# Row numbers of the first 128 tiles made from the sorted keys in SBUF, in a graph attention kernel

**Profiler page.** How to read it: one execution, slowest core, us unless ns; L and a number is a source line. 1 busy time by engine, 2 the same in 40 slices (tenths; PEclk the granted TensorE clock), 3 DMA queues, 4 the chain that set the end, 5 groups by cost and what they waited for, 6 DMA issues and landing times. The chain is left out here.

```text
span 3476.0 us, 35242 instructions
## 1 busy us (share of the span) xinstructions
PE 2002.0 (58%) x8007; PEld 1189.8 (34%) x8008; DVE 2561.7 (74%) x6020; ACT 160.3 (5%) x434; POOL 1893.0 (54%) x1960
## 2 busy tenths in 40 slices
PE   1221113555666555556566666655556146999999
PEld 1211101122332222223232232222223124888887
DVE  9999987777777777777877777777777355555554
ACT  0000002000000000000000000000000000000000
POOL 1410057777777777777777777777772763300000
PEclk6555555877778877777777778877777567999999
DMA  2100021111111111111111111111110116855544
GB/s 94 41 0 0 0 59 37 29 30 29 31 32 30 31 30 30 30 30 30 30 30 31 30 31 31 30 30 30 30 25 7 28 23 165 221 220 230 229 192 192
DMA packets 108045, 211.27 MB, mean 61 GB/s; under 512 B 60979, under 2 KB 64115, under 8 KB 95311
## 3 DMA queue, kind: packets, MB, share of 16 engines
q0 software_dynamic: 62016, 65.49, 12.8%
q1 hardware_dynamic: 44024, 127.19, 9.5%
q10 hardware_dynamic: 1808, 16.64, 1.3%
HBM read 94.65 MB, written 113.16 MB: 60 GB/s over the span
## 5 line engine op out<-in xcount | busy, mean ns | idle before, releaser
L1364 POOL DMA_INDIRECT layer_fetched<-table,layer_rows_now x1792 | 1734.0, 968 | 613.8 <-issue 545.5
L1422 PE MATMUL layer_ps_sum<-layer_onehot,layer_fetched 128*65 128x256 f32 (+1 forms) x3584 | 1172.8, 436 | 342.1 <-DVE layer_onehot L1586 281.7
L1586 DVE SCALAR_TENSOR_TENSOR layer_onehot<-layer_ps_weights,layer_places_now,layer_weights_now 128x256 f32<-128x256 f32 (+1 forms) x1792 | 827.3, 464 | 34.8 <-issue 33.7
L1422 PEld LDWEIGHTS layer_ps_sum<-layer_onehot,layer_fetched 128*65 128x65 f32 x3584 | 436.9, 153 | 955.8 <-DVE layer_onehot L1586 904.7
L1568 DVE TENSOR_TENSOR graph_acc<-graph_acc,layer_ps_sum 65x256 f32 (+1 forms) x1792 | 718.1, 401 | 49.9 <-PE layer_ps_sum L1422 29.5
L1817 DVE TENSOR_TENSOR dense_results<-dense_ps,dense_fc_b 128x500 f32<-128x500 f32 x400 | 271.4, 679 | 252.8 <-PE dense_ps L1872 252.8
L1872 PE MATMUL dense_ps<-dense_w_high,dense_x_low 128*128 128x500 f32 x800 | 312.8, 391 | 0.7 <-DVE dense_x_low L1804 0.7
L1872 PE MATMUL dense_ps<-dense_w_low,dense_x_high 128*128 128x500 f32 x800 | 312.0, 390 | 0.0
L1872 PE MATMUL dense_ps<-dense_w_high,dense_x_high 128*128 128x500 f32 x800 | 311.9, 390 | 0.0
L1401 PE MATMUL layer_ps_scores<-all_ident,layer_fetched 128*64 128x128 f32 (+1 forms) x112 | 29.5, 413 | 344.1 <-DMA layer_fetched<-table,layer_rows_now 344.1
L1498 DVE TENSOR_TENSOR layer_own_loop<-layer_ps_scores,graph_marks 64x256 f32<-64x256 f32 (+1 forms) x30 | 11.9, 398 | 251.9 <-PE layer_ps_scores L1401 251.9
(11 more groups left out here) (325 smaller groups left out, 1882.5 us busy)
## 6 DMA issues: line engine op xcount, KB each, us to landing
out<-dense_results SPq DMA_DIRECT2D x80, 1250.0 KB, 4.4
layer_fetched<-table,layer_rows_now POOLq DMA_INDIRECT x1792, 2.5
dense_raw<-in_L_rec_fc_w ACTq DMA_DIRECT2D x4, 2500.0 KB, 12.6
dense_fc_b<-in_L_rec_fc_b ACTq DMA_DIRECT2D x5, 1250.0 KB, 13.3
table<-sort_table SPq DMA_DIRECT2D x1, 3369.1 KB
table<-update_rows_now SPq DMA_DIRECT2D x24, 134.0 KB, 2.9
sort_nodes<-in_L_rec_service_emb SPq DMA_DIRECT2D x1, 3125.0 KB
sort_table<-in_L_rec_service_emb SPq DMA_DIRECT2D x1, 3125.0 KB
```

The costliest lines, as they stand in the source:

```text
L1364: nc.gpsimd.indirect_dma_start(fetched[:, r, :], None, table, bass.IndirectOffsetOnAxis(ap=rows_now[:, r:r + 1], axis=0)).then_inc(landed[ ...
L1422: nc.tensor.matmul(ps_sum[r % SLOTS][0:LOADS, 0:heads * P], fetched[:, half * rows + r, 0:LOADS], onehot[:, r % SLOTS].rearrange("p h c -> ...
L1586: v.scalar_tensor_tensor(out=onehot[:, r % SLOTS, :, :], in0=lane_close.unsqueeze(1).to_broadcast([P, heads, P]), scalar=places_now[:, r:r ...
```

**Timings so far.**

| what | us |
|---|---|
| median of 3 runs | 3478.76 (3477.21 to 3479.38) |
| profiled execution, its own time | 3477.79 |
| its span in the trace | 3476.0 |
| VectorE busy | 2561.7 (74%) |
| TensorE busy, matmuls | 2002.0 (58%) |
| GpSimd busy | 1893.0 (54%) |
| ScalarE busy | 160.3 (5%) |

**Task.**

```python
N = service_emb.shape[0]
loops = jnp.arange(N)
src = jnp.concatenate([edge_index[0], loops])
dst = jnp.concatenate([edge_index[1], loops])
user_vec = user_emb[user_idx]
g = gat_conv(service_emb, src, dst, W1, att_src1, att_dst1, b1, heads=2)
g = jax.nn.elu(g)
g = gat_conv(g, src, dst, W2, att_src2, att_dst2, b2, heads=1)
ctx = g[context_idx]
x = jnp.concatenate([user_vec, ctx.reshape(ctx.shape[0], -1)], axis=1)
return x @ fc_w + fc_b

# gat_conv: softmax over the edges that enter a node, and a weighted sum
h = (x @ W).reshape(N, heads, Fout)
e = leaky_relu(einsum(h, att_src)[src] + einsum(h, att_dst)[dst], 0.2)
ex = exp(e - segment_max(e, dst)[dst])
alpha = ex / (segment_sum(ex, dst)[dst] + 1e-16)
out = segment_sum(h[src] * alpha[:, :, None], dst) + bias
```

**Patch.** At the end of the sort block TensorE transposes the first 8 partitions of the sorted keys, in 16 pieces of 128 columns, and VectorE makes the 128 x 128 row numbers from them with eight operations. They go to `rows_now`, which is now allocated ahead of the sort. In layer one GpSimd raises `rows_copied` by itself. The indexing stage handles all 14 blocks in one pass, with one load of keys, and no longer transposes and copies the row numbers of block 0.

```diff
@@ weights_and_sort
+        tiles_per = COLS // P
+        first_parts = 2 * ROWS // tiles_per
...
+            pe.wait_ge(sorted_keys, 1)
+            for c in range(tiles_per):
+                last = nc.tensor.transpose(turned[:, c * first_parts:(c + 1) * first_parts],
+                                           key_a[0:first_parts, c * P:(c + 1) * P], ident[0:first_parts, 0:first_parts])
+            last.then_inc(first_turned, 1)
...
             dve.sem_inc(sorted_keys, 1)
+            first_key, field, node, edge, loop, own = (key_b[:, n * P:(n + 1) * P] for n in range(6))
+            dve.wait_ge(first_turned, 1)
+            mine.then(v.tensor_copy(first_key.rearrange("e (p c) -> e c p", c=tiles_per),
+                                    turned[:, 0:P].rearrange("e (c p) -> e c p", p=first_parts)))
+            mine.did(v.tensor_scalar(field.bitcast(I32), first_key.bitcast(I32), 1, FIELD,
+                                     ALU.logical_shift_right, ALU.bitwise_and))
+            mine.did(v.tensor_scalar(node.bitcast(I32), first_key.bitcast(I32), NODE_AT, FIELD,
+                                     ALU.logical_shift_right, ALU.bitwise_and))
+            mine.settle()
+            mine.did(v.tensor_copy(edge, field.bitcast(I32)))
+            mine.did(v.tensor_copy(own, node.bitcast(I32)))
+            mine.settle()
+            mine.then(v.tensor_scalar(loop, edge, 0.0, None, ALU.is_equal))
+            mine.then(v.scalar_tensor_tensor(out=own, in0=own, scalar=1.0, in1=loop, op0=ALU.add, op1=ALU.mult))
+            mine.then(v.scalar_tensor_tensor(out=keep["rows_now"][:, :], in0=edge, scalar=-1.0, in1=own,
+                                             op0=ALU.add, op1=ALU.add))
@@ index_tiles
-    parts = [(0, 1), (1, BLOCKS)]
+    parts = [(0, BLOCKS)]
...
-                nc.tensor.transpose(to[:, 0:P], row[:, b, :], keep["ident"][:, :])
+                if b:
+                    nc.tensor.transpose(to[:, 0:P], row[:, b, :], keep["ident"][:, :])
...
-                if b == 0:
-                    v.tensor_copy(rows_now[:, :], of[:, 0:P]).then_inc(rows_copied, 2)
-                else:
+                if b:
                     v.tensor_copy(keep["rows"][:, cols], of[:, 0:P])
@@ sum_messages
-        rows_now = m.sbuf("rows_now", [P, 2 * rows], I32)
+        rows_now = keep["rows_now"][:, 0:2 * rows]
...
             if meanwhile:
+                pool.sem_inc(rows_copied, 2)
                 meanwhile["gpsimd"](pool)
```

More of the change, by code:

```diff
@@ L199, in weights_and_sort @@
         sorted_keys = m.sem("sorted_keys")
+        first_turned = m.sem("first_turned")
         stored = m.sem("stored")
@@ L555, in _, with index_tiles @@
             dve.sem_inc(sorted_keys, 1)
-def index_tiles(nc, dram, keep, m, scratch, ps_free, rows_now, rows_copied):
-    parts = [(0, 1), (1, BLOCKS)]
+            first_key, field, node, edge, loop, own = (key_b[:, n * P:(n + 1) * P] for n in range(6))
[14 more added lines that the diff above has]
+                                             op0=ALU.add, op1=ALU.add))
+def index_tiles(nc, dram, keep, m, scratch, ps_free):
+    parts = [(0, BLOCKS)]
     at = [6 * COLS]
@@ L1313, in sum_messages @@
         added = m.sem("added")
-        meanwhile = meanwhile(m, ps_sum, rows_now, rows_copied, added) if meanwhile else {}
+        meanwhile = meanwhile(m, ps_sum, added) if meanwhile else {}
         pairs = always // 2
@@ L1925, in program @@
             keep |= {
-                "rows": m.sbuf("rows", [P, TILES], I32),
+                "rows": m.sbuf("rows", [P, TILES], I32), "rows_now": m.sbuf("rows_now", [P, 2 * ROWS], I32),
                 "places": m.sbuf("places", [P, TILES]),
@@ L1943, in program, with meanwhile @@
             update = node_updates(nc, dram, keep, Mem(nc, graph, "update"), acc)
-            def meanwhile(inner, ps_free, rows_now, rows_copied, added):
+            def meanwhile(inner, ps_free, added):
                 def clear(dve, lo, hi):
                     nc.vector.memset(flat[0:LOADS, lo:hi], 0.0).then_inc(added, 2 if lo == 0 else 1)
-                index = index_tiles(nc, dram, keep, inner, flat, ps_free, rows_now, rows_copied)
+                index = index_tiles(nc, dram, keep, inner, flat, ps_free)
                 choose = choose_granules(nc, dram, keep, inner, flat, ps_free, index["marked"], clear)
```

**Effect.** About level: a run takes 0.14% less time than it did.

| | us |
|---|---|
| median of 22 executions, changed | 3473.68 (3472.35 to 3477.29) |
| median of 22 executions, before, same chip | 3479.45 (3474.83 to 3481.31) |
| ratio, changed to before | 0.9986, 95% interval 0.998 to 0.9992 |
| profiled execution of the changed kernel, its own time | 3477.29 |

The kernel is 0.14% faster: 4.9 us by the ratio (2.8 to 7.0 by its interval), 5.8 us by the two medians. The two profiled executions lie only 0.5 us apart (3477.79 and 3477.29). So their spans say nothing of the gain, and the traces are read here step by step.

What follows compares the result with a forecast made beforehand. GpSimd was taken to bound the kernel from the sort's end to layer one's end. 6.7 us saved, less 0.8 and less 0.3, gave minus 5.6 us: 3473.2 us, range 3471.0 to 3475.8.

Steps and rivals of the forecast that it cites:

- The main cause: From sort end through layer one: the first gather's start on GpSimd shifts all of layer one and what follows one for one.
- The chain taken out: Start of layer one: without the load, small operations, transposes and copy, GpSimd starts at about 461.6, not 468.28; 6.7 us saved.
- The tail of the sort: End of sort: 16 added transposes and eight VectorE operations end the block up to 2 us later, likely 0.8.
- The single pass: Layer one's indexing: one pass makes thirteen VectorE operations one thirteenth longer under the gathers, giving back some 0.3 us.
- The slow rival: Early layer one: first ten gathers stretch from 1.25 to over 2 us, sort's tail grows 2 us; about 3481 us; chance 0.04.

**Why the prediction was right in its sum and wrong in several of its terms.**

**The main cause, confirmed.** The gain is the earlier start of GpSimd's gathers at the beginning of layer one. In the changed kernel GpSimd starts its first gather 1.05 us after layer one begins, and in the kernel before 6.9 us after. The gathers run back to back at 1.25 us each through the layer, but for some stalls, while TensorE waits for them (346.1 us in total in the changed kernel), so the end of the program follows the start of the chain. With the changed kernel's first gather held back by ScalarE copies of 5.8 us, the kernel took 3488.5 us, against 3481.2 us without the hold and 3485.4 to 3486.8 us for the kernel before on that chip. With 18.2 us of copies it took 3495.7 us. Between the two holds the start of the 65th gather moved by 7.1 us and the median by 7.2 us. Single traces blur this: by the last gather of layer one the traced execution of the changed kernel led that of the kernel before, on one chip, by 0.1 us only, where it had led by 4.65 us at the 65th. The two traces of the kernel before differ by 4.5 us over the same stretch. So the medians carry the size of the gain.

**The sum.** Forecast: 5.6 us saved, 3473.2 us, range 3471.0 to 3475.8. Measured: 3473.68 us, 4.9 us saved by the ratio (2.8 to 7.0), 5.8 us by the medians. The traces of both kernels from one chip split it as follows, up to the 65th gather (a stall is what a gather takes beyond the pace of 1.25 us, start to start):

| step | before | changed | difference |
|---|---|---|---|
| last key sorted, store of the keys issued | 456.49 | 458.60 | +2.11 |
| from there to the start of layer one | 4.82 | 5.07 | +0.25 |
| from there to the first gather | 6.90 | 1.05 | -5.85 |
| stalls of the first 64 gathers | 32.14 | 30.98 | -1.16 |
| start of the 65th gather | 580.25 | 575.60 | -4.65 |

**The chain taken out.** The load, the thirteen small operations, the transposes and the copy were to be worth 6.7 us, with the first gather 0.3 us after the start of layer one. GpSimd needs 1.05 us from that start to its first gather, so the term is 5.85 us.

**The tail of the sort, over-sized.** The tail is the 16 transposes and eight VectorE operations that make the row numbers. It was to delay the block by 0.8 us, between 0 and 2. (Begun at 456.4, operations of 3.1 to 5.2 us end at 459.5 to 461.6, not 459.7 to 461.8; the slip is within the range.) The 16 transposes took 1.87 us and the tail ended 4.0 us after the store's issue. Layer one starts 4.8 us after that issue without a tail and 4.9 to 5.2 us with it, so it costs 0.2 us. What failed was to count the block as free once the store's traffic ends: that left 1.5 us until the next block's first instruction unaccounted for, and the tail hides in part of it. Layer one starts 0.9 to 1.1 us after the tail's last operation, where it had started 1.5 us after the store's traffic.

**The end of the sort, a term that was missing.** With the tail's code alone added to the kernel before, the kernel took 3489.1 us, 2.3 us more than before. The sort ended 2.1 us later, because TensorE's clock rose later: 16 transposes at 181 us took 3.6 us at a granted clock of 0.50 instead of 1.97 us at 1.00, long before any added instruction runs. That place accounts for 1.4 us. With only the added VectorE operations the sort ended as before (456.4 us), with only the added transposes at 457.5 us. So it goes with TensorE's code, as far as one trace each can say; why the whole tail costs twice as much as its transposes, and the mechanism, are not shown. This took back over a third of the 5.85 us.

The Trainium skill, "TensorE: Matmul & The Clock Gate", in its section "What's actually happening", says that the clock of an idle array is halved and released by activity, and that the moment of release varies from run to run. The two levels agree with these rows. A variation from run to run does not show at the end of the sort: two traces of before put it at 456.4 us, two of the changed kernel at 458.5 us, and the measurement decides.

**The single pass: the term about right, a larger gain by luck.** Indexing all blocks in one pass was to give back 0.3 us by making VectorE's operations longer beside the gathers. (They grow from 12 blocks to 13, by one twelfth, not one thirteenth.) That is about what the rows show: stalls of 4.7 us while the indexing runs in the kernel before, 5.0 and 5.3 us in the two traces of the changed kernel (and 5.0 with the indexing put back to two passes, so where the gathers fall plays a part too). Yet the stalls of the first 64 gathers fell by 1.2 us in all, and with the indexing put back to two passes they were back (32.2 us) and the kernel took 3485.2 us. The fall lies elsewhere. Of it 1.1 us is one gather at about 515 us, beside a VectorE operation of 2.3 us. In the six traces with two passes this gather starts 0.12 us after the operation and takes 3.0 us; in the four with a single pass it starts 0.04 us after it and takes 0.95 us, and the next takes 1.89. Another 0.35 us is a stall that comes before the 65th gather in one kernel and after it in the other. The prediction had no such term, and could not have: a gain of 1.1 us that hangs on 0.1 us of alignment is luck.

**The slow rival.** It had the key loads and the indexing stretch the first ten gathers from 1.25 to over 2 us each. The first five kept their pace (four of them started beside the key loads, before the indexing), the sixth took 2.1 to 2.4 us start to start in the two traces, and the next seven 1.8 to 2.0. The sort's end did grow by 2 us, as that rival feared, but by the clock and not by the tail's own work.

The right total thus rests partly on errors that cancel: 2.1 us too little cost in the sort and 0.85 us too much credit for the chain taken out stand against 0.55 us too much cost in the tail and 1.5 us less of stalls than forecast, most of it the one gather (2.11 + 0.85 - 0.55 - 1.46 = 0.95, the step from 5.6 to 4.65). That the sum came out is luck in these terms; that the start of the gathers sets the time is not.

**What to carry to other kernels.**

Where one engine issues a long chain without a gap, the time of its first instruction was worth its size at the end, by the medians; look for the first instruction of the bottleneck and what it waits for. Work that needs only data already in SBUF can hide behind a store and the end of a block, but measure that shadow from the issue of the store to the first instruction of the next block, not to the end of its traffic. After a change on TensorE's program compare also the stretches ahead of it. For gains of some microseconds trust medians of many executions, and marks in the trace near the change, not two spans. Before a gain is credited to a stage, look which instructions got shorter: here most of it was one gather elsewhere.

**What the runs showed of the hardware.**

A gather that GpSimd issues is stretched beside some long operations of VectorE and not beside others. The timeline of the changed kernel:

```profile
502.56 4.43 DVE L929 TENSOR_TENSOR_SCAN graph_acc<-graph_acc 128x2048 f32<-128x2048 f32 x1
503.53 4.21 POOL L1390 DMA_INDIRECT layer_fetched<-table,graph_rows_now  x1 [0.30 <-issue]
...
506.90 4.40 DVE L930 TENSOR_TENSOR_SCAN graph_acc<-graph_acc 128x2048 f32<-128x2048 f32 x1
508.05 4.01 POOL L1390 DMA_INDIRECT layer_fetched<-table,graph_rows_now  x1 [0.30 <-issue]
```

Each of the two gathers ends just after a scan does (507.74 after 506.99, 512.06 after 511.30) and takes 4.21 and 4.01 us, where 0.94 us is the usual figure. Length alone does not do it. The changed kernel, run again:

```profile
552.77 12.01 DVE L1973 MEMSET graph_acc<- 65x14336 f32 x1 [2.93 <-issue]
553.09 0.95 POOL L1390 DMA_INDIRECT layer_fetched<-table,graph_rows_now  x1 [0.30 <-issue]
554.34 0.94 POOL L1390 DMA_INDIRECT layer_fetched<-table,graph_rows_now  x1 [0.30 <-issue]
```

Beside this fill of 12 us every gather kept its 0.94 or 0.95 us, and so did one inside a TENSOR_REDUCE of 2.28 us (525.80 to 526.74). The stalls add up to 31 to 32 us over the first 64 gathers in every trace but the one whose first gather was held back by 18.2 us of ScalarE copies (27.3 us), six times the gain of this change. The Trainium skill, "SBUF — State Buffer", section "Who interferes with whom", says that a VectorE instruction with two inputs in SBUF contends with a GpSimd instruction that reads SBUF. The scan has both its inputs and the gather its row numbers there, so these rows fit it; no run here took the long operations away.

A gather can also slip through: one that started 0.04 us after a two-input operation of 2.36 us took 0.95 us, where one that started 0.12 us after it took 3.0 us (four and six traces).
